# First pass of a four-branch gating kernel: large-unit statistics and the first running-maximum copy on ScalarE, a four-row row-sum bank, and a row-maxima tree that ends at fourteen rows

### What does this kernel compute?

```python
def _branch(x5, w, g, b, axis):
    y = jnp.moveaxis(x5, axis, 1)
    p = jnp.stack([y.max(axis=1), y.mean(axis=1)], axis=1)
    z = lax.conv_general_dilated(p, w, window_strides=(1, 1, 1), padding=[(1, 1), (1, 1), (1, 1)], ...)
    mu = z.mean()
    var = ((z - mu) ** 2).mean()
    z = (z - mu) * lax.rsqrt(var + EPS) * g + b
    return x5 * jnp.moveaxis(jax.nn.sigmoid(z), 1, axis)

x5 = _gn(x).reshape(B, T, c, h, w_)
y1 = _branch(x5, w_str, gamma[0], beta[0], 2)   # pools over channels
y2 = _branch(x5, w_sr,  gamma[1], beta[1], 1)   # pools over frames
y3 = _branch(x5, w_trh, gamma[2], beta[2], 3)   # pools over rows
y4 = _branch(x5, w_trw, gamma[3], beta[3], 4)   # pools over columns
```

### Which lines change?

ScalarE takes the sum of a large unit while copying it, and its sum of squares in a second pass (`Square`, to a scratch buffer); `bn_stats` stays for the other two kinds, and a short chain makes mean and variance at the end. The copy of an entry half's first tile into the running maximum `TACC` goes from VectorE to ScalarE. The row-sum bank holds 4 rows (224 columns) instead of 8. The tree of row maxima ends at 14 rows instead of 7, one operation earlier, and the reduction over it reads 14 rows.

```diff
-HB = CH
+HB = CH // 2
@@ ScalarE, unit()
-                before = q_of(kind, u - ring) + 1 if u >= ring else 0
-                act.wait_ge(unit_stat, e * NU + before)
                 if kind == "2":
-                    dst, src = Z2B[:, u % RING2, :], src[:, 0:CB2 * N2]
-                elif kind == "34":
+                    src = src[:, 0:CB2 * N2]
+                    nc.scalar.activation(Z2B[:, u % RING2, :], src, ACT.Copy, accum_out=S2[:, 0, e, u:u + 1])
+                    nc.scalar.activation(JUNK3[:, q % 2, :], src, ACT.Square,
+                                         accum_out=S2[:, 1, e, u:u + 1]).then_inc(unit_out, 1)
+                    return
+                before = stat_of(kind, u - ring) + 1 if u >= ring else 0
+                act.wait_ge(unit_stat, e * NSTAT + before)
+                if kind == "34":
@@ ScalarE, step1(), after rows(8, AROWS)
+                if tile_here and t2 == 0:
+                    if not (first and j2 == 0):
+                        act.wait_ge(t_maxed, m2)
+                    nc.scalar.copy(TACC[:, 0], V[:, j2 % SLOTS, :]).then_inc(t_maxed, 1)
@@ VectorE, stat()
-                if kind == "2":
-                    ins = nc.vector.bn_stats(S2[:, e, u, :], Z2B[:, u % RING2, :])
-                elif kind == "34":
+                if kind == "34":
@@ VectorE, step1()
-                    if t == 0:
-                        nc.vector.tensor_copy(TACC[:, 0], v).then_inc(t_maxed, 1)
-                    elif t < T - 1:
+                    if 0 < t < T - 1:
                         nc.vector.tensor_tensor(TACC[:, 0], TACC[:, 0], v, ALU.max).then_inc(t_maxed, 1)
...
                     nc.vector.tensor_tensor(HT[:, 0:14 * W], HT[:, 0:14 * W], HT[:, 14 * W:28 * W],
                                             ALU.max).then_inc(h_max, 1)
-                    dve.wait_ge(h_max, 3 * m + 2)
-                    nc.vector.tensor_tensor(HT[:, 0:7 * W], HT[:, 0:7 * W], HT[:, 7 * W:14 * W],
-                                            ALU.max).then_inc(h_max, 1)
...
-                                                      dims(HS[:, j % RINGH, :], 2 * e, (QO, ACROSS), (1, 2), (W, CH // W)),
+                                                      dims(HS[:, j % RINGH, :], 2 * e, (QO, ACROSS), (1, 2), (W, HB // W)),
...
-                                                      dims(HT, 2 * e, (QO, ACROSS), (1, 2), (W, 7)), AX.X, ALU.max)
+                                                      dims(HT, 2 * e, (QO, ACROSS), (1, 2), (W, 14)), AX.X, ALU.max)
@@ TensorE, step1()
-                    for ch in range(CHUNKS):
-                        ins = nc.tensor.matmul(PS[:, HSUM + par, 0:HB], IDN, V[:, i % SLOTS, ch * CH:(ch + 1) * CH],
-                                               start=(ch == 0), stop=(ch == CHUNKS - 1))
+                    for ch in range(HW // HB):
+                        ins = nc.tensor.matmul(PS[:, HSUM + par, 0:HB], IDN, V[:, i % SLOTS, ch * HB:(ch + 1) * HB],
+                                               start=(ch == 0), stop=(ch == HW // HB - 1))
```

More of the change, by code:

```diff
@@ L163, in build @@
         KG = take(24)
-        S2 = take(B, UNITS2, 6)
+        S2 = take(2, B, UNITS2)
+        S2M = take(4)
         S34 = take(2, B, UNITS34, 6)
@@ L180, in build @@
         JUNK2 = take(AROWS, W, dt=BF16)
+        JUNK3 = take(2, CB2 * N2, dt=BF16)
         P34 = take(HALVES, ROW34)
@@ L352, in q_of, with stat_of @@
             return units.index((kind, u))
+        by_dve = [unit for unit in units if unit[0] != "2"]
+        NSTAT = len(by_dve)
+        def stat_of(kind, u):
+            return by_dve.index((kind, u))
         def pooled(g, kind, t, branch):
@@ L387, in free_slot @@
             eng.wait_ge(maxed, n)
+            eng.wait_ge(t_maxed, n)
             eng.wait_ge(w_summed, n)
@@ L571, in _ @@
                 sp.wait_ge(st_out[g], 16 * B)
-            sp.wait_ge(unit_stat, B * NU)
+            sp.wait_ge(unit_stat, B * NSTAT)
             sp.wait_ge(unit_mm, B * NU)
@@ L634, in step1 @@
                 rows = v[:, AROWS * W:DFROM * W].rearrange("p (h w) -> p h w", w=W)
-                eng.wait_ge(h_max, 3 * n + 3)
+                eng.wait_ge(h_max, 2 * n + 2)
                 if not (first and i == 2):
@@ L924, in step1 @@
                     nc.vector.tensor_tensor(half, v[:, 0:HW // 2], rest, ALU.max).then_inc(h_max, 1)
-                    if t or not (first and j == 0):
+                    if t:
                         dve.wait_ge(t_maxed, m)
-                    if t == 0:
-                        nc.vector.tensor_copy(TACC[:, 0], v).then_inc(t_maxed, 1)
-                    elif t < T - 1:
+                    if 0 < t < T - 1:
                         nc.vector.tensor_tensor(TACC[:, 0], TACC[:, 0], v, ALU.max).then_inc(t_maxed, 1)
-                    else:
+                    elif t:
                         planes_free(dve, b if i >= 2 else b - 1, g, first)
@@ L937, in step1 @@
                         ins.then_inc(t_maxed, 1)
-                    dve.wait_ge(h_max, 3 * m + 1)
+                    dve.wait_ge(h_max, 2 * m + 1)
                     nc.vector.tensor_tensor(HT[:, 0:14 * W], HT[:, 0:14 * W], HT[:, 14 * W:28 * W],
-                                            ALU.max).then_inc(h_max, 1)
-                    dve.wait_ge(h_max, 3 * m + 2)
-                    nc.vector.tensor_tensor(HT[:, 0:7 * W], HT[:, 0:7 * W], HT[:, 7 * W:14 * W],
                                             ALU.max).then_inc(h_max, 1)
@@ L968, in step1 @@
                 for e, q, kind, u in placed(b, i - 1) if i else placed(b - 1, STEPS - 1):
-                    stat(e, q, kind, u)
+                    if kind != "2":
+                        stat(e, q, kind, u)
                 if tile_here:
@@ L973, in step1 @@
                                             apply_transpose=True).then_inc(maxed, 1)
-                    dve.wait_ge(h_max, 3 * m + 3)
+                    dve.wait_ge(h_max, 2 * m + 2)
                     for e in range(2):
                         ins = nc.vector.tensor_reduce(half_of(pooled(g, 0, t, 0), e),
-                                                      dims(HT, 2 * e, (QO, ACROSS), (1, 2), (W, 7)), AX.X, ALU.max)
+                                                      dims(HT, 2 * e, (QO, ACROSS), (1, 2), (W, 14)), AX.X, ALU.max)
                     ins.then_inc(maxes_up, 1)
@@ L987, in _ @@
             run(dve, step1)
-            dve.wait_ge(unit_stat, B * NU)
+            dve.wait_ge(unit_stat, B * NSTAT)
+            dve.wait_ge(unit_out, B * NU)
             link(nc.vector.bn_aggr(FIN[0:H, 0, 0:2], S1[0:H].rearrange("p a b c -> p (a b c)")))
-            link(nc.vector.bn_aggr(FIN[:, 1, 0:2], S2.rearrange("p a b c -> p (a b c)")))
+            link(nc.vector.tensor_reduce(S2M[:, 0:2], S2.rearrange("p a b c -> p a (b c)"), AX.X, ALU.add))
+            link(nc.vector.tensor_scalar(FIN[:, 1, 0:2], S2M[:, 0:2], 1.0 / (B * UNITS2 * CB2 * N2), None, ALU.mult))
+            link(nc.vector.tensor_tensor(S2M[:, 2:3], FIN[:, 1, 0:1], FIN[:, 1, 0:1], ALU.mult))
+            link(nc.vector.tensor_tensor(FIN[:, 1, 1:2], FIN[:, 1, 1:2], S2M[:, 2:3], ALU.subtract))
+            link(nc.vector.tensor_scalar(FIN[:, 1, 1:2], FIN[:, 1, 1:2], 0.0, None, ALU.max))
             for s in range(2):
```

### What does the profiler show before the change?

How to read it: one execution, slowest core, us unless ns; L and a number is a source line. 1 busy time by engine, 2 the same in 40 slices (tenths; PEclk the granted TensorE clock), 3 DMA queues, 4 the chain that set the end, 5 groups by cost and what they waited for, 6 DMA issues and landing times.

```text
span 3771.1 us, 47035 instructions
## 1 busy us (share of the span) xinstructions
PE 3084.7 (82%) x12772; PEld 1628.9 (43%) x12772; DVE 3194.1 (85%) x2878; ACT 2055.4 (55%) x5885; POOL 1791.1 (47%) x1271
## 2 busy tenths in 40 slices
PE   5577887887887888888888886558898898888988
PEld 2234444444544444444444443324444444444444
DVE  6999999999999999999899899147777677776776
ACT  3666665666666666666566664034444544445443
POOL 2897787787787788688688688000000000000000
PEclk7688998998999899899988898779999999999999
DMA  3256665665665665666665663838999989999898
GB/s 107 97 190 193 180 211 186 177 216 186 189 207 188 196 195 197 194 195 195 185 213 170 200 210 116 233 113 338 358 356 360 367 346 352 358 362 371 341 360 327
DMA packets 234117, 899.06 MB, mean 238 GB/s; under 512 B 80408, under 2 KB 144712, under 8 KB 178376
## 3 DMA queue, kind: packets, MB, share of 16 engines
q1 hardware_dynamic: 233847, 896.16, 69.0%
HBM read 575.64 MB, written 320.43 MB: 238 GB/s over the span
## 4 chain that ended last, share of the span: by engine, by line
POOL 28%; issue 25%; DVE 19%; PE 17%; ACT 6%; DMA 2%; SPq 1%; POOLq 1%; DVEq 0%; ACTq 0%
POOL S L645 8%; PE PS L1192 7%; PE PS L1195 7%; POOL S L657 5%; DVE S L1042 4%; POOL S L667 4%; POOL S L653 4%; POOL S L650 3%; ACT S L784 3%; POOL S L666 3%; ACT S L802 3%; DVE S L972 2%; DVE S L945 2%; DVE S L406 2%; DVE S L410 1%
## 5 line engine op out<-in xcount | busy, mean ns | idle before, releaser
L1091 PE MATMUL PS<-S 120*128 120x392 f32 (+3 forms) x2304 | 868.3, 537 | 93.6 <-DMA S<-p_d 93.5
L645 POOL TENSOR_TENSOR S<-S 128x3136 f32<-128x3136 f32 x96 | 657.5, 6849 | 378.9 <-DVE S L942 373.0
L802 ACT ACTIVATE S<-PS,S 128x1344 f32<-128x1344 f32 (+1 forms) x384 | 455.5, 1220 | 665.1 <-PE PS L1195 661.6
L1116 PE MATMUL PS<-S 128*128 128x448 f32 x1792 | 734.4, 563 | 28.7 <-DMA S<-w_trw 16.3
L1192 PE MATMUL PS<-S 112*128 112x448 bf16 (+1 forms) x2688 | 678.7, 361 | 83.0 <-ACT S L802 82.3
L1042 DVE SCALAR_TENSOR_TENSOR S<-S 128x3136 f32<-128x3136 f32 x128 | 445.8, 3482 | 326.3 <-ACT S L802 326.3
L1195 PE MATMUL PS<-S 128*128 128x448 bf16 x2688 | 672.0, 358 | 0.0
L1091 PEld LDWEIGHTS PS<-S 120*128 120x128 f32 x2304 | 507.5, 226 | 371.5 <-issue 361.4
L1116 PEld LDWEIGHTS PS<-S 128*128 128x128 f32 x1792 | 348.1, 198 | 346.0 <-issue 326.4
L728 ACT ACTIVATE S<-S 128x56 bf16<-128x56 f32 x2048 | 480.0, 237 | 0.0
L945 DVE TENSOR_REDUCE S<-S 128x28 f32<-128x1568 f32 x256 | 444.4, 1777 | 0.0
(11 more groups left out here) (102 smaller groups left out, 3640.3 us busy)
## 6 DMA issues: line engine op xcount, KB each, us to landing
S<-x SPq DMA_DIRECT2D x256, 1568.0 KB, 9.1
out<-S SPq DMA_DIRECT2D x128, 1568.0 KB, 6.3
S<-p_d SPq DMA_DIRECT2D x768, 122.5 KB
p_d<-S SPq DMA_DIRECT2D x16, 3360.0 KB, 9.9
S<-p_d SPq DMA_DIRECT2D x192, 140.0 KB
z_d<-S SPq DMA_DIRECT2D x128, 196.0 KB, 9.0
S<-z_d SPq DMA_DIRECT2D x16, 1568.0 KB, 11.0
p_d<-S SPq DMA_DIRECT2D x16, 1344.0 KB, 13.7
```

The costliest lines, as they stand in the source:

```text
L645: nc.gpsimd.tensor_tensor(TACC[:, 1], TACC[:, 1], v, ALU.add).then_inc(t_summed, 1)
L802: nc.scalar.activation(AB[:, j % 2, 3 * CH * gr:3 * CH * gr + nb * CH].rearrange("p (n c) -> p n c", c=CH), PS[:, bank:bank + nb, 0:CH], A ...
L1091: last = nc.tensor.matmul(dst, band_[:, tap, :], src, start=(number == 0), stop=(number == TAPS - 1), skip_group_check=True)
L1116: ins = nc.tensor.matmul(PS[:, HSUM + par, 0:HB], IDN, V[:, i % SLOTS, ch * CH:(ch + 1) * CH], start=(ch == 0), stop=(ch == CHUNKS - 1))
```

### How long did it take before?

| | before |
|---|---|
| median of 3 runs | 3770.5 us (3769.93 to 3772.81) |
| the profiled execution: its time, its span | 3772.92 us, 3771.1 us |
| busy over the span: TensorE, VectorE, ScalarE, GpSimd | 82%, 85%, 55%, 47% |
| 300 to 2200 us, first pass: length of a steady step (VectorE, start of L924 to start of L924) | 17.02 us |
| VectorE busy from 300 to 800, and from 1300 to 1800 us | 476.41 and 486.64 of 500 us |
| ScalarE, one pass over a whole tile with an output in float32 (L746) | 2988 ns |
| GpSimd idle ahead of L645, put down to VectorE L942, over the span | 373.0 us |

### Faster or slower?

Run time went down by 2.3%.

| | before | after |
|---|---|---|
| median | 3770.22 us (3764.77 to 3772.81, 4 runs) | 3681.8 us (3674.16 to 3686.64, 4 runs) |
| ratio to before | | 0.9765, 95% interval 0.9745 to 0.9786 |
| profiled execution: time, span | 3772.92, 3771.1 us | 3674.16, 3672.4 us |
| first pass: start of VectorE's first tree to start of its last (128 tiles) | 2278.00 us | 2187.75 us |

The changed kernel is 88.4 us faster by the medians. The first pass alone gained 90.3 us. The second pass was as long as before: its windows of 1271 and 1272 us hold the same 528 instructions of VectorE, 930.8 us busy in both.

A forecast was written before the change was run, and what follows sets the result against it. VectorE was taken to set the first pass's step: net some 139 us less work, 91 after first-tile losses, less 10 for GpSimd, so about 80 us less. Forecast 3690 us, 3640 to 3745 in 8 of 10 cases.

The forecast's parts named there:

- VectorE's terms: First pass, over 128 tiles and units: VectorE loses 71 us of statistics, 73 of the tree's last level, 34 of copies.
- The fold of the row sums: VectorE's strided reduction of the row-sum bank: half the row sums saves about 0.2 us, 256 times, 51 us.
- the longer reduction: VectorE's strided reduction behind the tree of row maxima: twice the maxima costs 0.35 us, 256 times, 90 us.
- First-tile steps: 16 steps, ScalarE gets 3 us more in each and sets them: they give nothing, 34 us and some 14 more lost.
- a close second: GpSimd, held up by VectorE's work on two operands, comes close behind a shorter VectorE step: 10 us taken off.
- The sum: Whole kernel: net some 139 us less for VectorE, 91 left, 10 off for GpSimd, about 80 us less, 3690 us.
- The way to slower that the forecast named: GpSimd holds ordinary steps near 17 us, ScalarE lengthens first-tile steps by 3 us: near 3810 us; slower had chance 0.06.

### Why the prediction came out, and which of its steps did not

The changed kernel took 3681.8 us where 3690 was forecast, within 3640 to 3745. The main cause is the forecast one: VectorE sets the length of the first pass's steps, and it has less to do in each. Ten of an entry's 16 steps, those that neither the wait for units nor the loop's end touches, shrank from 173.01 to 165.57 us, and the whole first pass from 2278.0 to 2187.8. With one part undone at a time those ten steps grew by 3.11 us (bank of eight rows), 2.30 (statistics on VectorE), 1.30 (copy on VectorE) and 0.87 (tree to seven rows), 7.58 in all, against the 7.44 gained together. So the parts add up, and each of the four paid.

*VectorE's terms.* The forecast took 71 us of statistics, 73 of the tree's last level and 34 of copies off VectorE, by the lengths of their records. The records were right (0.557, 0.571 and 2.09 us), but a record of VectorE runs some 0.08 us into the next, and a removed instruction gives back its distance to the next start: 0.473 us for a statistics instruction and 2.02 for a copy, 12 us less than forecast in all. The tree's last level gave back more than its record. It begins only when the level ahead of it has ended, while the reduction behind it reads other data and waits for neither: from the start of the level ahead to the start of that reduction it was 1.48 us before (1012.04 to 1013.52 us) and 0.88 after (591.90 to 592.78), so 0.60 a step. The fold of the row sums was forecast to save 51 us, the longer reduction to cost 90; 256 x (561 - 339) ns = 57 and 256 x (852 - 490) ns = 93 came out. This estimate held. Together VectorE's own work shrank by 132 us where 139 were forecast.

*First-tile steps.* These are the 16 steps that copy the first tile of an entry's half into the running maximum, and here the forecast failed. It said that with the copy ScalarE would set them, that they would give nothing, and that 48 us were lost so. ScalarE's new work had the size forecast (2.80 us a copy and 0.57 a large unit), and VectorE does wait for it now. But the steps went from 15.95 and 16.20 us to 14.70 and 14.48, 8 x (1.25 + 1.72) = 24 us of gain; VectorE waited only 0.88 and 0.59 us in them, 12 us over the pass, and longer two-operand instructions took some 8. What was missed is ScalarE's own standing time: in such a step it had waited 0.8 to 2.1 us for a unit's matmuls, and 2.0 to 4.2 us for the reciprocal at the end, and the copy went into that. With a one-column memset in VectorE's loop where the copy had been, and then with the copy itself, the kernel took 3708.9 and 3727.4 us: 18.5 us for the copy's work, so its move did pay.

*GpSimd.* The forecast took off 10 us since GpSimd is held up by VectorE's two-operand instructions (those that read two tensors) and would be a close second. The size is near: those instructions grew by 128 x 65 ns for the first tree level, and 14.6 us over the four groups of them in the tree and the running maximum (8.3, 1.4, 2.8 and 2.0). But the path differs: GpSimd doesn't set the pace (ahead of its largest operation it still waits 293.2 us for VectorE, 373.0 before), its late small operations make VectorE's next tree longer. In an entry's first step the first level takes 2.22 us on average after the change, 1.77 before; in one of them, beside a level of 2.22 us, three GpSimd operations that need 1.69 us elsewhere took 3.84. That the shorter tree paid goes with this. By the records it adds 20 us to VectorE's own work (93 more in the reduction, 73 less in the tree). Undoing it nevertheless made the kernel 11 us slower, at 3692.5 us, because the remaining two-operand instructions grew by 2.0 us in ten steps where the undone tree saved 1.15 by its records. Releasing GpSimd one level earlier on top of that changed nothing, 3691.8 us. So, as far as these two runs show, what counts is how much two-operand time stands in a step, and not when GpSimd starts. The Trainium skill's page "SBUF — State Buffer", section "SBUF: two separate sides", describes a port pair of VectorE and GpSimd as an exclusive lock, which a VectorE instruction with two SBUF inputs takes against a GpSimd operation that reads SBUF. Both directions are in these traces: before the change GpSimd's 56-element operation took 4.37 us instead of 0.39 beside VectorE's running maximum and the tree level behind it, and after it VectorE's first level took 2.22 us beside GpSimd's three operations.

*The sum.* The forecast had 91 us from the steps other than the first-tile ones, less 10 for GpSimd. They gave about 68 (8.46 us in each of 8 entries). VectorE's work in them shrank by 88 us, and longer two-operand instructions took back 7. The term that the forecast's sum put at nothing is the two steps an entry that end with a wait for ScalarE's units: VectorE's wait there grew from 8.58 to 10.36 us an entry, 14 us in all, and the steps hardly shrank (19.54 and 23.46 us before, 18.98 and 23.77 after). Against that stand the 24 us that the first-tile steps gave. Two errors met, so that the total came nearer than its parts is luck. The way to slower that the forecast named, with ordinary steps held near 17 us by GpSimd and the first-tile steps 3 us longer, did not come: ordinary steps fell from 16.99 and 17.04 to 16.22 and 16.74 us. Its price of 3810 us was also added up too low, as 16 x 3 us alone make 3818.

*What a part is worth by its whole time.* Undone alone, the four parts cost 51, 46, 39 and 11 us, 147 in all, where all of them gave 88. The excess comes from a stall of VectorE at the end of its loop over entries, in which it waits for nothing that the profile shows. It was 15.3 us over six passes before the change and 13.9 after it (9.6 on the loop's first instruction, 4.3 a few behind it), so it hardly enters the measured gain; with the statistics back it was 51.4, with the copy back 41.2, with the bank of eight rows 22.4 and with the tree to seven rows 15.0. Next to no work was enough for it: one-column memsets of 59 ns, with their waits, in the copy's place gave a stall of 46.1 us and a kernel 27 us slower. Moving the loop by 128 instructions left it at 52.0 and 40.0. So it is the presence of the instructions in the loop, and not their work, that brings it. Why so few bring it is open; other lengths and shifts were not tried. That VectorE waits for its instructions after the jump back is supported by the traces: in the six runs with a long stall, each of the 36 stalls ended 1.56 to 2.00 us after an 8 KB packet of instructions had landed that began during the stall. For which engine such a packet is, the profile does not tell, so this is not shown to the end. The Trainium skill's page "Runtime: NRT & Kernel Launch", section "Instruction fetch mechanics", says that a taken branch whose target is outside the engine's current window makes it wait for a fetch; the place of the stall and the packets agree, its length of 1.2 to 12.0 us from kernel to kernel is what these runs add. Open is also the statistics' share of the six other steps of an entry, which that stall covers in the run that was to show it.

### What carries over to other kernels?

Where one engine sets a step, sum what leaves it by distances from start to start, counting with them what waited for the removed instruction or what it waited for, and then look in the receiving engine's own step for standing time before calling it full: here 2.8 us of copy went into it. Two-operand VectorE work was worth more here than its own time, as GpSimd ran beside it. Before a part's worth is read from an undo, compare the steps that it touches and look at the loop's end; a run with the same instructions and none of the work tells the code's cost from the work's.

### What did the hardware show that was not expected?

- A reduction of VectorE over rows of 56 columns with a stride took 340 and 562 ns for sums over 112 and 224 elements, and 492 and 854 ns for maxima over 196 and 392, so 1.98 and 1.85 ns an added element. Over adjacent elements it is 1.04: 727 and 1777 ns for 560 and 1568.
- The stall at the end of VectorE's loop went from 1.2 to 2.5 us a pass to 6.6 to 9.2 by one short instruction, with its wait, in two of the loop's 16 steps.
- TensorE's row sums in 28 matmuls of 224 columns instead of 14 of 448 took as long: 744.0 us busy in all, where the kernel before had 734.4.
